# Moving the 32-column regrouping of the gate matrix from its load to its store, and the first transpositions of its stream behind a layer's end

## The edit

The store of a block of gates now writes four transfers of 32 partitions each, regrouped, so that a block lies in memory as the transposition wants it; its load is one plain transfer of 128 lines of 12,800 bytes. In the second and later rounds (`add_out`, not taken with these inputs) the accumulating store is regrouped in the same manner. Semaphore counts follow. The six transpositions between the third layer's sums (`EARLY`) go; the first four now stand between the steps behind that product, and the others follow.

```diff
-            def gated_out(b, h0, h1):
-                sp.dma_start(g_dram[b * P:b * P + P, h0 * P:h1 * P], g_row[b % 2][:, h0:h1, :].rearrange("p h d -> p (h d)")
-                             ).then_inc(s_stored[b % 2], 16)
+            def gated_out(b, i0, i1):
+                grouped = g_dram[b * P:b * P + P, :].rearrange("(j c) (s x) -> s c j x", c=SQ, s=4)
+                for i in range(i0, i1):
+                    sp.dma_start(grouped[i], g_row[b % 2][SQ * i:SQ * i + SQ, :, :].rearrange("c h d -> c (h d)").rearrange(
+                        "c (j x) -> c j x", j=4)).then_inc(s_stored[b % 2], 16)
...
             for b in range(NB):
                 if b:
                     sp.wait_ge(s["evac"], 3 * NL * b + 6 + 3 * 4)
-                    gated_out(b - 1, 0, 12)
+                    gated_out(b - 1, 0, 2)
                     sp.wait_ge(s["evac"], 3 * NL * b + 6 + 3 * 8)
-                    gated_out(b - 1, 12, NB)
+                    gated_out(b - 1, 2, 4)
                 counts_out(b)
...
-                for j in range(4):
-                    sp.dma_start(rows[b % RING][SQ * j:SQ * j + SQ, :].rearrange("c (s x) -> c s x", s=4),
-                                 g_dram[b * P:b * P + P, SQ * NB * j:SQ * NB * (j + 1)].rearrange("(s c) x -> c s x", s=4)
-                                 ).then_inc(s_row[b % RING], 16)
+                sp.dma_start(rows[b % RING], g_dram[b * P:b * P + P, :]).then_inc(s_row[b % RING], 16)
...
             def square_off(b):
-                dve.wait_ge(s_row[b % RING], 64 * (b // RING + 1))
+                dve.wait_ge(s_row[b % RING], 16 * (b // RING + 1))
...
                     if g == RING:
                         dve.wait_ge(s["counted"], NB * BYACT)
-                    if RING <= g < RING + EARLY:
-                        square_off(g - RING)
...
             output(5)
+            square_off(0)
             output(6)
             centre(5)
             node(0)
             vary(5)
+            square_off(1)
             node(1)
             norm(5)
+            square_off(2)
             node(2)
+            square_off(3)
             node(3)
-            for b in range(EARLY, KEEP):
+            for b in range(4, KEEP):
                 square_off(b)
```

More of the change, by code:

```diff
@@ L807, in add_out @@
                 w = r * NB + b
-                done, gates = 32 * (w - NB) + 16, 51 * r + 2 * b - 45
+                done, gates = 80 * (w - NB) + 16, 51 * r + 2 * b - 45
                 pool.wait_ge(s["evac"], 3 * NL * w + (3 * NL + 6))
@@ L815, in add_out @@
                 gate(gates + 1)
[L816 to L819, removed]
+                grouped = g_dram[bass.ds(b * P, P), :].rearrange("(j c) (s x) -> s c j x", c=SQ, s=4)
+                for i in range(4):
+                    pool.dma_start(grouped[i], g_row[par][SQ * i:SQ * i + SQ, :, :].rearrange("c h d -> c (h d)").rearrange(
+                        "c (j x) -> c j x", j=4), accum_op=ALU.add, max_dma_last_dim=NP).then_inc(s["further"], 16)
+                pool.wait_ge(s["further"], done + 80)
             def first(r):
@@ L849, in widen @@
             def widen():
-                pool.wait_ge(s_stored[0], 48 * (NB // 2 + 2))
-                pool.wait_ge(s_stored[1], 48 * (NB // 2 + 1))
+                pool.wait_ge(s_stored[0], 80 * (NB // 2 + 2))
+                pool.wait_ge(s_stored[1], 80 * (NB // 2 + 1))
                 pool.dma_start(c_dram, c16_dram).then_inc(s["further"], 16)
@@ L869, in counts_out @@
                 sp.dma_start(c16_dram[b * P:b * P + P, :], c_row[b % 2][:, :, :].rearrange("p h d -> p (h d)")).then_inc(s_stored[b % 2], 16)
-            def gated_out(b, h0, h1):
-                sp.dma_start(g_dram[b * P:b * P + P, h0 * P:h1 * P], g_row[b % 2][:, h0:h1, :].rearrange("p h d -> p (h d)")
-                             ).then_inc(s_stored[b % 2], 16)
+            def gated_out(b, i0, i1):
[3 more added lines that the diff above has]
+                        "c (j x) -> c j x", j=4)).then_inc(s_stored[b % 2], 16)
             for par in range(2):
-                for i in range(3):
-                    sp.dma_start(prime_dram[3 * par + i], k["ones"][:, 0:4]).then_inc(s_stored[par], 16)
+                for i in range(5):
+                    sp.dma_start(prime_dram[5 * par + i], k["ones"][:, 0:4]).then_inc(s_stored[par], 16)
             sp.wait_ge(k["starts"], 32)
@@ L883, in _ @@
                     sp.wait_ge(s["evac"], 3 * NL * b + 6 + 3 * 4)
-                    gated_out(b - 1, 0, 12)
+                    gated_out(b - 1, 0, 2)
                     sp.wait_ge(s["evac"], 3 * NL * b + 6 + 3 * 8)
-                    gated_out(b - 1, 12, NB)
+                    gated_out(b - 1, 2, 4)
                 counts_out(b)
[L888 to L891, removed]
+            gated_out(NB - 1, 0, 2)
+            gated_out(NB - 1, 2, 4)
+            sp.wait_ge(s_stored[0], 80 * (NB // 2 + 2))
+            sp.wait_ge(s_stored[1], 80 * (NB // 2 + 1))
         @block.scalar
@@ L935, in begin @@
                 if again(r):
-                    act.wait_ge(s["further"], 32 * (w - NB) + 16)
+                    act.wait_ge(s["further"], 80 * (w - NB) + 16)
                 else:
-                    act.wait_ge(s_stored[par], 24 * b + (48 - 24 * par))
+                    act.wait_ge(s_stored[par], 40 * b + (80 - 40 * par))
             def positive(v, g):
@@ L1250 @@
 WIDTH = (NB + 1) // 2
-EARLY = 6
 def split(nc, c, v, parts, here):
@@ L1769, in wide @@
                 output(4)
-                for b in range(EARLY):
-                    square_off(b)
                 c.sem, c.n = common
@@ L1850, in four_layers @@
     g_dram = nc.dram_tensor("g_blocks", [NB * P, NP], F32).ap()
-    prime_dram = nc.dram_tensor("prime", [6, P, 4], F32).ap()
+    prime_dram = nc.dram_tensor("prime", [10, P, 4], F32).ap()
     full = [P, NB, F]
```

## The computation

```python
def gin(h, src, dst, W1, b1, W2, b2):                  # third layer
    agg = segment_sum(relu(h[src]), dst, 3125)
    return relu(relu((h + agg) @ W1 + b1) @ W2 + b2)

def gated_mean(h, row, col, edge_feature, W_edge, b_edge, W_node, b_node):   # last layer
    gate = sigmoid(edge_feature @ W_edge + b_edge)[:, 0]
    xp = h @ W_node.T + b_node
    summed = segment_sum(gate[:, None] * xp[col], row, 3125)
    cnt = segment_sum(ones, row, 3125)
    return summed / maximum(cnt, 1.0)[:, None]
```

## Baseline

| | |
|---|---|
| time, median of 3 runs | 1145.72 us (1145.34 to 1149.16) |
| the profiled execution's own time | 1146.52 us |
| its span | 1144.8 us |
| PE / DVE / ACT busy | 77% / 79% / 51% of the span |
| DMA loads of `g_blocks` | 100 of 400 KB, from 910.13 us on |
| last transposition of the stream starts | 1126.40 us |

### One profiled run, no edit

The page is one execution under the profiler, slowest core; times in us unless marked ns, Lnnn a source line. Parts: engine busy times, 40 slices in busy tenths (PEclk is TensorE's granted clock), DMA queues, the critical chain, the costliest instruction groups (busy, mean ns, idle before and its releaser), DMA issues. The chain is left out here.

```text
span 1144.8 us, 33469 instructions
## 1 busy us (share of the span) xinstructions
PE 881.5 (77%) x14240; PEld 607.6 (53%) x14240; DVE 901.6 (79%) x1285; ACT 582.3 (51%) x1994; POOL 170.9 (15%) x316
## 2 busy tenths in 40 slices
PE   0794378888888888888888886499999897797555
PEld 0362344454455445444554453399999896453322
DVE  9977889999999999999999995666679657255454
ACT  0763566666566666665666562699992211100000
POOL 4807511112111211211112110000000000000000
PEclk9887789999899999998999998599999999598777
DMA  9922222222223222322232223970000199689994
GB/s 200 249 110 52 71 89 89 116 119 117 109 96 120 116 90 116 144 90 113 92 124 111 94 117 122 392 322 3 2 2 2 36 210 209 123 167 210 212 210 90
DMA packets 42345, 144.65 MB, mean 126 GB/s; under 512 B 13300, under 2 KB 13894, under 8 KB 41670
## 3 DMA queue, kind: packets, MB, share of 16 engines
q1 hardware_dynamic: 37014, 133.21, 39.2%
q0 software_dynamic: 2912, 7.92, 2.7%
q10 hardware_dynamic: 2256, 1.23, 0.5%
HBM read 78.63 MB, written 63.71 MB: 124 GB/s over the span
## 5 line engine op out<-in xcount | busy, mean ns | idle before, releaser
L1132 PE MATMUL b_ps<-b_mv,b_soh 64*128 64x50 bf16 (+1 forms) x9600 | 189.1, 189 | 110.0 <-DVE b_mv L1021 69.5
L1132 PEld LDWEIGHTS b_ps<-b_mv,b_soh 64*128 64x128 bf16 x9600 | 162.4, 95 | 160.3 <-DVE b_mv L1021 104.8
L1354 PE MATMUL layers_ps<-layers_u,layers_c 128*128 128x192 bf16 x2500 | 212.5, 248 | 12.4 <-ACT layers_u L1529 9.9
L1354 PEld LDWEIGHTS layers_ps<-layers_u,layers_c 128*128 128x128 bf16 x2500 | 209.3, 99 | 18.1 <-issue 8.7
L942 ACT ACTIVATE b_pos<-b_ps,k_coef 128x1024 f32<-128x1024 f32 x100 | 92.8, 928 | 131.2 <-PE b_ps L1132 131.2
L924 ACT ACTIVATE b_c_row<-b_ps 128x300 bf16<-128x300 f32 (+1 forms) x275 | 117.2, 426 | 81.2 <-PE b_ps L1132 76.2
L1021 DVE TENSOR_TENSOR b_mv<-b_mv,b_parts 128x2808 bf16<-128x2808 bf16 x100 | 148.2, 1482 | 0.0
L1059 DVE TENSOR_TENSOR b_y<-b_sim,b_ps 128x512 f32<-128x512 f32 (+1 forms) x175 | 110.1, 629 | 39.7 <-PE b_ps L1186 33.8
L1683 DVE STREAM_TRANSPOSE layers_c<-layers_c 128x3200 f32<-128x3200 f32 x25 | 87.4, 3505 | 63.9 <-DMA layers_c<-g_blocks 63.8
L1538 ACT ACTIVATE k_passed<-layers_c 128x128 bf16<-128x128 bf16 x450 | 131.4, 295 | 0.0
L1354 PE MATMUL layers_ps<-layers_c,layers_y 128*64 128x416 f32 (+1 forms) x400 | 92.9, 613 | 39.0 <-DVE layers_c L1683 39.0
(11 more groups left out here) (272 smaller groups left out, 1094.7 us busy)
## 6 DMA issues: line engine op xcount, KB each, us to landing
layers_c<-g_blocks SPq DMA_DIRECT2D x100, 400.0 KB, 22.8
c_blocks<-b_c_row SPq DMA_DIRECT2D x25, 800.0 KB, 3.3
layers_c<-c_blocks SPq DMA_DIRECT2D x12, 1600.0 KB, 26.7
g_blocks<-b_g_row SPq DMA_DIRECT2D x13, 832.0 KB, 3.6
g_blocks<-b_g_row SPq DMA_DIRECT2D x13, 768.0 KB, 3.4
g_blocks<-head_odd SPq DMA_DIRECT2D x12, 832.0 KB, 3.7
g_blocks<-head_odd SPq DMA_DIRECT2D x12, 768.0 KB, 3.3
prep_attr<-in_edge_attr SPq DMA_DIRECT2D x2, 1883.0 KB
```

The source lines that it names most:

```text
L1132: return nc.tensor.matmul(out, lhsT, rhs, start=start, stop=True, skip_group_check=True)
L1354: return nc.tensor.matmul(out_, lhsT, rhs, start=start, stop=True, skip_group_check=True)
```

## A guess before measuring

The prediction took the kernel to be bound by loading the gate matrix from about 930 us to the last transposition at 1126.40 us. Sum: 1145.7 - 54 (earlier stream end) + 5 (given back) = 1097 us, range 1085 to 1118.

## Measured

Change in run time: -5.1%.

The changed kernel takes 1089.81 us (median; 1084.1 to 1093.73) against 1147.44 us before (1145.34 to 1151.41). The ratio is 0.949, with a 95% interval of 0.944 to 0.954: 5% faster. The profiled execution took 1093.73 us, with a span of 1092.1 us.

What follows compares the result with a forecast made beforehand.

Steps and rivals of the forecast that it cites:

- Where the load was the limit: From about 930 us to the last transposition at 1126.40 us, gate loading binds: 211 GB/s, 7.8 us a block.
- The load's rate: Gate load in long pieces to 128 partitions: 4.1 us a block instead of 7.8 us; the count matrix reached 390 GB/s.
- The earlier last sum: Third layer's end: without the early transpositions, the last sum, at 972.56 us before, comes about 10 us earlier.
- The four transpositions on VectorE: After the last sum: the first four transpositions add some 14 us on VectorE, partly under TensorE's work, ending near 997 us.
- The stream: After the fourth transposition: 21 at 3.51 us need 74 us, node products about 4; end near 1076 us, 54 us less.
- 5 us given back: Allowance against the 54 us gain for stalls, a load pace a little above 3.5 us and a clock that may fall.
- The tail: After the last transposition: the tail stays, with no change in time.
- The store: In the build: the store goes from two to four transfers and is expected to hide behind the build.
- The strongest way to the other side: Load stays at 211 GB/s, limited by something else than piece shape: 21 blocks of 7.8 us, about 1166 us; slower 0.05.

Runs made afterwards that it cites:

- the best order: Regrouping alone with six early transpositions, plus blocks 8 to 10 transposed ahead of the fifth node product's addition: 1073.95 us, ratio 0.941.
- the regrouping load with 4 lines outermost: Kernel before, its regrouping load cut into four transfers of 128 partitions, one 3,200-byte piece for every partition: 1331.43 us, ratio 1.169.

## Review

### Why the prediction was right

The main cause, stated outright: a block of 1.6 MB of gates now comes in within 3.85 us instead of 7.8 us, because one transfer writes 128 partitions where each of four wrote 32. The old load set the pace of the third layer's sums and of the last 12 blocks of the stream: VectorE waited 63.8 us for gates. Now it waits 1.4 us, and TensorE and VectorE set the pace in all but a few late blocks. The kernel takes 1089.8 us instead of 1147.4 us, and 1097 us was forecast, with a range of 1085 to 1118 us.

- **Where the load was the limit.** The forecast had the kernel bound by the load from 930 us to the last transposition. It was not so between the last sum and about 1040 us: VectorE had no wait for a gate there, TensorE was busy without a gap from 1000.00 to 1043.4 us, and from 1000 to 1027 us the queue ran at 151 GB/s in place of 211. The sum did not use this reading, since it counted the new stream from the fourth transposition and took the old end from the trace.
- **The load's rate.** The forecast took 4.1 us a block, from the rate at which the count matrix came in, 390 GB/s (which is 4.2 us), with something off for longer pieces. Measured: 3.85 us where a load was still waited for. It named long pieces and 128 partitions together as the reason; the second is the cause, and the length is worth 6% of the rate. Long pieces of 12,800 bytes to 32 partitions ran at 215 GB/s, and the kernel took 1159.5 us. Pieces of 3,200 bytes to 128 partitions ran at 402 GB/s, and the kernel took 1089.55 us.
- **The earlier last sum.** Forecast: about 10 us earlier, by taking the transpositions out from between the sums. Measured from the first gate load: 62.4 us before, 52.5 us after. The size is right and the cause half right. With the fast load and the six transpositions left in place it is 52.5 us as well, so with this load it needed no move: the wait for the slow load, not the transposition, had held the sums.
- **The four transpositions on VectorE.** Forecast: the fourth ends near 997 us. Measured: 999.7 us, in an execution that reached its first gate load 8.2 us later than the one before. Relative to the first gate load it came 5.5 us earlier than reckoned, and most of this is a term that the forecast lacked: between the third layer's last two steps on TensorE stood an idle gap of 7.48 us before and of 1.71 us after.
- **The stream.** Forecast: its last transposition ends 54 us earlier, with 5 us given back for stalls and a lower clock. Measured from the first gate load it ends 59.0 us earlier, and the clock did not fall: it was 1.00 from 1020 to 1050 us, with TensorE busy throughout, and 0.94 from there to the last transposition. In the part of the old stream that waited for loads, from 1043 to 1130 us, TensorE was busy for 47.6 of 86.6 us and the clock was 0.77.
- **The tail.** Forecast: unchanged. Measured: 1.9 us shorter, with the last block's products at a clock of 1.00 from 1079 us on, where they had taken 5.46 us at 0.55.
- **The store.** Forecast: hidden behind the build. ScalarE waited for it for 3.4 us in the changed kernel's build. With the old store put back beside the plain load, and six transpositions between the sums, the kernel took 1081.1 us, against 1083.5 us with the new store and the same order, a difference within the spread. Ahead of the stream the profiled execution after lost 8.2 us, mostly spread between executions (23.5 or 21.9 us for a step of the build, by the granted clock). From the first gate load on it saved 60.9 us, so the 52.7 us between the two profiled spans lie close to the 49 us of the forecast in part by luck. The 11.9 us by which 60.9 exceeds 49 are the 5.0 us more up to the stream's end (mostly the shorter gap), the 5 us given back that were not needed, and 1.9 us of the tail.
- **What the forecast did not ask:** whether the later transpositions were any good. They are a loss in either setting. Moved alone, with the slow load, they made 1159.9 us, 2.2% slower than before, since the loads stood idle while the third layer ended. With the regrouping alone, the transpositions left where they were, the kernel took 1078.2 and 1083.5 us, where the changed kernel took 1089.8 and 1089.6 us, in other sets. The ratios to the kernel before overlap (0.950 and 0.948 against 0.949 and 0.956), but from the first gate load to the end it is 168.3 us against 173.8 and 173.7: the move costs 5.5 us.
- **The strongest way to the other side** was a load that stays at 211 GB/s, with 1166 us. The kernel that loads by 32 partitions shows that outcome: 1159.5 us at 215 GB/s. The condition wasn't met, but its price was right within 7 us.

### What to carry to other kernels

If a permutation has to be made by a DMA, put it on the side whose transfers have slack, and let the transfer that sets the pace write all 128 partitions, with many lines outermost on both sides (128 and 128 gave 413 GB/s here, 4 and 128 gave 103); compare the rate and the DMA share of the slow load with another load of the same kernel to see what is missing. When the pace changes owner, look again at what had been placed around it: work put between two waits of an engine costs nothing there if it fits, and the same work behind them may lie on the path. An engine that idles ahead of a result that it only passes on can be given the next pieces of the stream first: three transpositions placed so, with the early ones kept, gave 1073.95 us, the best kernel of this study within its spread.

### What the runs showed of the hardware

- A full DMA share does not mean full rate. 211 GB/s came at a share of 1.04 (four transfers of 32 partitions), 413 to 427 GB/s at 1.00 to 1.01 (one of 128). With a source whose outermost size was 4, the share was 0.26 and the rate 103 GB/s, though 128 partitions were written.
- The regrouped stores, from 32 partitions in 3,200-byte pieces, occupy the engines for longer: 400 KB landed after a median of 5.0 or 4.3 us, by the buffer, where 832 KB from 128 partitions in pieces of 6,656 bytes took 3.6 or 3.7 us, and the DMA share of the build rose from 0.27 to 0.44 with the same 109 and 108 GB/s. For a load the number of partitions was the reason; for a store it was not tested apart from the pieces.
- The gap on TensorE behind the third layer's branch was long in the one trace in which the slow gate load filled the DMA engines there. Here are one row of TensorE's timeline before, in a window with a DMA share of 1.04, and one after, with a share of 0.03:

```profile
979.72 0.39 PE L1387 MATMUL layers_ps<-k_ident,layers_acc 128*64 128x128 f32 x1 [7.48 <-issue]
```

```profile
973.44 0.27 PE L1386 MATMUL layers_ps<-k_ident,layers_acc 128*64 128x128 f32 x1 [1.71 <-issue]
```

In the four other traces with no gate load in flight there (the move alone, the load by 32 partitions, the regrouping alone, the best order) the gap is 1.3 to 1.7 us. With loads in flight at a DMA share of 0.27 (the regrouping load with 4 lines outermost) it is 0.78 us, so a load in flight alone does not make it long. (The 4.41 us of the kernel with eight early transpositions ended with its late sum.) The profile shows a queue for instructions among the DMA queues, with one packet inside the gap of 7.48 us. That the engine's code stood behind the loads is a guess from this; no run tested it.
